# Reordering the prologue of an adaptive-layernorm transformer block: loads, layernorm rows, and the products of h's low part

## What was changed

The identity moves from the head of x to the head of the modulation weights. The first third of the modulation weights is issued second instead of third, and x's second part third. The first projection weights (head 0) are issued after ScalarE's exponential of c, and those of head 1 after x's second part has arrived. There are 10 warm matmuls at the start instead of 13. VectorE does batch 0's normalised rows before batch 1's variance, and copies the modulation out and scales batch 0's right half before it goes on to batch 1's root and rows. ScalarE rounds batch 0's h before it touches the second head's weights. On TensorE, batch 1's transposes come after the first four products of batch 0, and in the first two chunks the products with h's low part of both batches come last. VectorE's statistics of tiles 4 to 7 come behind both low parts.

```diff
@@ -56,10 +56,11 @@
 PAIR_W = 2 * 2 * KT * DH + KT * 2 * DH + 2 * D
 
 
-HEAD = P + KT * B
-
-
-WARM, WARM_ROWS = 13, 3
+HEAD = KT * B
+THIRD = KT * 2 * D
+
+
+WARM, WARM_ROWS = 10, 3
 
 
 def adaln_block_kernel(nc, x, wattn, wffn, wmod, mask, out):
@@ -78,9 +79,11 @@
 
 
         x_all = sb("x_all", [P, HEAD + NT * D])
-        ident, cT_row = x_all[:, 0:P], x_all[:, P:HEAD]
+        cT_row = x_all[:, 0:HEAD]
         x_sb = x_all[:, HEAD:HEAD + NT * D].rearrange("p (t d) -> p t d", t=NT)
-        wmod_sb = sb("wmod_sb", [P, 3, KT, 2 * D])
+        wmod_all = sb("wmod_all", [P, P + 3 * THIRD])
+        ident = wmod_all[:, 0:P]
+        wmod_sb = wmod_all[:, P:P + 3 * THIRD].rearrange("p (t k n) -> p t k n", t=3, k=KT)
         mask_sb = sb("mask_sb", [P, REACH + S])
 
         silu_c = sb("silu_c", [P, 3, KT * B])
@@ -210,7 +213,8 @@
                 sp.dma_start(x_all[:, start:end], x[:, start:end]).then_inc(x_in[n], 16)
 
             def load_wmod(third):
-                sp.dma_start(wmod_sb[:, third, :, :], wmod[:, third, :, :]).then_inc(wmod_in[third], 16)
+                start, end = (P if third else 0) + third * THIRD, P + (third + 1) * THIRD
+                sp.dma_start(wmod_all[:, start:end], wmod[:, start:end]).then_inc(wmod_in[third], 16)
 
             def load(pair, raw, start, width, arrived):
                 sp.dma_start(raw, wattn[:, bass.ds(pair * PAIR_W + start, width)]).then_inc(arrived, 16)
@@ -242,10 +246,11 @@
                 load_ffn(pair)
 
             load_x(0, 0, HEAD + 2 * D)
+            load_wmod(0)
             load_x(1, HEAD + 2 * D, HEAD + 4 * D)
-            load_wmod(0)
-            sp.wait_ge(x_in[0], 16)
+            sp.wait_ge(exp_c, 2)
             load_first_q_k(0, wqk_first)
+            sp.wait_ge(x_in[1], 16)
             load_first_q_k(1, wqk_in)
             sp.wait_ge(wmod_in[0], 16)
             load_x(2, HEAD + 4 * D, HEAD + NT * D)
@@ -545,7 +550,6 @@
             pe.wait_ge(silu_ready, 1)
             modulation_T(bank[7])
             transpose_rows(0, 0)
-            transpose_rows(0, 1)
             keep_warm(WARM_ROWS)
 
             def chunk(c, pair, half, i):
@@ -638,7 +642,8 @@
                     cols = slice(b * S, (b + 1) * S)
                     for k in range(KT):
                         last = pe.matmul(proj_bank[c][:, cols], wqk[w_part][:, 0, c, k, :], hT[h_part][:, k, cols],
-                                         start=w_part == 0 and h_part == 0 and k == 0, stop=h_part == 1 and k == KT - 1)
+                                         start=b == 0 and w_part == 0 and h_part == 0 and k == 0,
+                                         stop=b == 1 and h_part == 1 and k == KT - 1)
                     return last
 
                 for b in range(2):
@@ -646,9 +651,11 @@
                     for c in range(2):
                         products(c, b, 0, 0)
                     if b == 0:
+                        transpose_rows(0, 1)
                         pe.wait_ge(wqk_split, 1)
                     for c in range(2):
                         products(c, b, 1, 0)
+                for b in range(2):
                     pe.wait_ge(hT_ready, b + 1)
                     for c in range(2):
                         last = products(c, b, 0, 1)
@@ -875,9 +882,9 @@
             act.wait_ge(wqk_first, 16)
             round_first_qk(0)
             modulate_left(0)
+            round_both(0)
             act.wait_ge(wqk_in, 16)
             round_first_qk(1)
-            round_both(0)
             modulate_left(1)
             round_both(1)
             act.wait_ge(wv_in, 16)
@@ -1020,8 +1027,8 @@
                 for t in range(t0, t0 + n):
                     last = dve.bn_aggr(mv[:, t, :], stats[:, t, :])
                 link(last)
+                dve.tensor_scalar(root[:, 0, t0:t0 + n], mv[:, t0:t0 + n, 1], EPS, None, ALU.add).then_inc(var_ready, 1)
                 dve.tensor_scalar(root[:, 4, t0:t0 + n], mv[:, t0:t0 + n, 0], -1.0, None, ALU.mult)
-                dve.tensor_scalar(root[:, 0, t0:t0 + n], mv[:, t0:t0 + n, 1], EPS, None, ALU.add).then_inc(var_ready, 1)
 
             def root_step(k, t0, n):
 
@@ -1069,19 +1076,18 @@
             dve.tensor_tensor(silu_c[:, 2, :], silu_c[:, 0, :], cT_row, ALU.mult).then_inc(silu_ready, 1)
             dve.wait_ge(x_in[1], 16)
             ln_sums(2, 2)
-            ln_variance(2, 2)
             root_step(0, 0, 2)
             ln_rows(0, 0, 2)
+            ln_variance(2, 2)
+            copy_modT(0, bank[7])
+            modulate_half(0)
             root_step(1, 2, 2)
-            copy_modT(0, bank[7])
             ln_rows(0, 2, 2)
-            modulate_half(0)
             modulate_half(1)
             h_lo(0, 0)
+            h_lo(0, 1)
             dve.wait_ge(x_in[2], 16)
-            ln_sums(4, 2)
-            h_lo(0, 1)
-            ln_sums(6, 2)
+            ln_sums(4, 4)
             ln_variance(4, 4)
 
             def chunk_rest(c, half, i):
@@ -1307,8 +1313,9 @@
     order = _np.array(token_order())
     x = a["attn_hidden_states"][:, order, :].reshape(NT, P, D).transpose(1, 0, 2).reshape(P, -1)
     cT = by_partition(a["c"].T).reshape(P, -1)
-    x = _np.concatenate([_np.eye(P, dtype=_np.float32), cT, x], axis=1)
-    wmod = by_partition(a["wmod"]).reshape(P, KT, 3, 2 * D).transpose(0, 2, 1, 3)
+    x = _np.concatenate([cT, x], axis=1)
+    wmod = by_partition(a["wmod"]).reshape(P, KT, 3, 2 * D).transpose(0, 2, 1, 3).reshape(P, -1)
+    wmod = _np.concatenate([_np.eye(P, dtype=_np.float32), wmod], axis=1)
 
 
     q, k = order[:, None], order[None, :]
```

## The program it belongs to

```python
# x: (4, 256, 256); c: (4, 256); wmod: (256, 1536); 16 heads of 128; FFN 1024 wide
mod = (silu(c) @ wmod).reshape(4, 6, 1, 256)
sa, ca, ga, sb, cb, gb = (mod[:, i] for i in range(6))
ga = (2 * (ga >= 0) - 1) * maximum(abs(ga), 0.25)      # gb likewise
h = layernorm(x) * (1 + ca) + sa
x = x + ga * attention(h)       # q, k, v = h @ Wq, h @ Wk, h @ Wv; scores * 128**-0.5 + mask
                                # (|i-j| < 32, or i < 16, or j < 16); softmax; @ v; @ Wo
h = layernorm(x) * (1 + cb) + sb
x = x + gb * ((silu(h @ w_gate.T) * (h @ w_up.T)) @ w_down.T)
```

## The kernel as it stood

| | us |
|---|---|
| time, median of 3 runs (lowest to highest) | 393.02 (391.02 to 393.05) |
| time of the profiled execution | 392.68 |
| span of the profiled execution | 390.9 |
| TensorE busy | 380.9 (97% of the span) |
| VectorE / ScalarE / GpSimd busy | 247.7 / 204.8 / 198.5 |
| first matmul of the third chunk starts | 15.42 |

### One profiled run, no edit

The page is one execution under the profiler, slowest core; times in us unless marked ns, Lnnn a source line. Parts: engine busy times, 40 slices in busy tenths (PEclk is TensorE's granted clock), DMA queues, the critical chain, the costliest instruction groups (busy, mean ns, idle before and its releaser), DMA issues.

```text
span 390.9 us, 8423 instructions
## 1 busy us (share of the span) xinstructions
PE 380.9 (97%) x2744; PEld 353.0 (90%) x2744; DVE 247.7 (63%) x750; ACT 204.8 (52%) x548; POOL 198.5 (51%) x314
## 2 busy tenths in 40 slices
PE   8999999999999999999999999999998799999996
PEld 6869999989999999999999999999997799999886
DVE  5756666666666666666666666666768867362623
ACT  2556555555555555655555555555555735542420
POOL 2437874554366346435653554366479647422430
PEclk9899999999999999999999999999999999999999
DMA  6800106011210300030103001200100000000001
GB/s 235 293 1 1 29 3 223 8 29 30 92 27 0 112 9 27 0 121 0 27 0 121 0 27 21 99 27 0 40 2 1 2 3 0 2 29 0 28 2 54
DMA packets 7091, 16.80 MB, mean 43 GB/s; under 512 B 792, under 2 KB 1952, under 8 KB 6944
## 3 DMA queue, kind: packets, MB, share of 16 engines
q1 hardware_dynamic: 7072, 16.56, 12.8%
HBM read 15.50 MB, written 1.06 MB: 42 GB/s over the span
## 4 chain that ended last, share of the span: by engine, by line
PE 87%; POOL 6%; DVE 3%; ACT 2%; issue 2%; POOLq 0%; DVEq 0%; ACTq 0%
PE bank L203 25%; PE bank L204 25%; PE bank L205 25%; PE bank L531 2%; PE bank L597 2%; PE bank L600 2%; PE bank L598 2%; POOL acc L387 1%; POOL qkT_lo L484 1%; POOL x_all L388 1%; PE bank L599 1%; PE bank L640 1%; PE bank L515 1%; DVE wmod_sb L1251 1%; PE bank L539 1%
## 5 line engine op out<-in xcount | busy, mean ns | idle before, releaser
L902 ACT ACTIVATE prob<-prob,nmax 128x176 f32<-128x176 f32 (+1 forms) x128 | 59.9, 469 | 83.1 <-DVE nmax L1108 83.1
L311 POOL TENSOR_TENSOR prob<-prob,rinv 128x176 f32<-128x176 f32 x64 | 30.7, 480 | 117.2 <-DVE rinv L1116 117.2
L1122 DVE TENSOR_TENSOR pT_lo<-bank,pT_hi 128x432 fp32r<-128x432 f32 x64 | 38.9, 607 | 29.0 <-ACT pT_hi L908 28.8
L203 PE MATMUL bank<-hT_hi,wqk_hi 128*128 128x512 f32 x124 | 51.7, 417 | 0.0
L1096 DVE TENSOR_TENSOR qkT_lo<-bank,qkT_hi 128x512 fp32r<-128x512 f32 x64 | 43.7, 684 | 9.4 <-ACT qkT_hi L895 9.4
L205 PE MATMUL bank<-hT_hi,wqk_lo 128*128 128x512 f32 x124 | 48.6, 392 | 0.0
L204 PE MATMUL bank<-hT_lo,wqk_hi 128*128 128x512 f32 x124 | 48.5, 391 | 0.0
L908 ACT ACTIVATE pT_hi<-bank 128x432 fp32r<-128x432 f32 x64 | 33.9, 530 | 22.9 <-PE bank L600 22.9
L895 ACT ACTIVATE qkT_hi<-bank 128x512 fp32r<-128x512 f32 x64 | 38.0, 596 | 11.1 <-PE bank L205 8.3
L1108 DVE CUSTOM_DVE_ANT_0 prob<-bank,mask_sb 128x176 f32<-128x176 f32 (+1 forms) x128 | 43.6, 378 | 0.3
L1116 DVE RECIPROCAL rinv<-rsum 128x2 f32<-128x2 f32 x64 | 10.6, 166 | 45.3 <-ACT prob L902 45.2
(11 more groups left out here) (143 smaller groups left out, 1191.6 us busy)
## 6 DMA issues: line engine op xcount, KB each, us to landing
wqk_raw<-in_wattn SPq DMA_DIRECT2D x7, 512.0 KB, 4.2
wffn_raw<-in_wffn SPq DMA_DIRECT2D x8, 384.0 KB, 3.2
wv_raw<-in_wattn SPq DMA_DIRECT2D x8, 256.0 KB, 4.4
wo_raw<-in_wattn SPq DMA_DIRECT2D x8, 256.0 KB, 2.7
wmod_sb<-in_wmod SPq DMA_DIRECT2D x3, 512.0 KB, 5.3
gates_bc<-gates_scratch SPq DMA_DIRECT2D x1, 1024.0 KB, 4.6
out<-acc SPq DMA_DIRECT2D x8, 128.0 KB, 1.9
wqk_raw<-in_wattn SPq DMA_DIRECT2D x2, 256.0 KB, 3.6
```

Of the source, the lines that this page charges most:

```text
L203: pe.matmul(psum, a_hi, b_hi, start=first, stop=False)
L311: pool.tensor_tensor(prob[:, r, 0, 0:REACH], prob[:, r, 0, 0:REACH], rinv[:, r, 0:1].broadcast_to([P, REACH]), ALU.mult)
L902: act.activation(p, p, ACT.Exp, bias=nmax[:, i % 2, t:t + 1], scale=-1.0, accum_out=rsum[:, i % 2, t:t + 1]).then_inc(exp_done, 1)
L1122: dve.tensor_tensor(lo, pT_bank[:, 0:S + REACH], f(hi), ALU.subtract).then_inc(pT_lo, 1)
```

## On the chip

The kernel now needs 0.89% more time.

The changed kernel takes 395.5 us (median of 6 runs, 394.59 to 395.72) against 391.94 us (6 runs, 391.01 to 393.05): ratio 1.0089, 95% interval 1.0068 to 1.011, so 3.6 us slower. The profiled execution took 395.56 us.

What follows compares the result with a forecast made beforehand. From 15.4 us on, TensorE was taken to bound the kernel, so the sum was the third chunk's start at 15.42 us; batch 1's chain limited the gain to 0.6 to 1.0 us, 0.6 counted: 392.3 us, range 390.8 to 393.5.

Steps and rivals of the forecast that it cites:

- a third chunk 0.6 us earlier: TensorE's third chunk, started at 15.42 us before: 0.6 to 1.0 us is the most to gain, 0.6 us counted.
- the sum: The time at which TensorE's third chunk starts, 15.42 us before; an earlier start there comes off the end.
- the warm rows would end near 5.8 us and the modulation near 7.5: TensorE's start: warm rows end near 5.8 us instead of 7.1, modulation near 7.5 instead of 8.8, if its weights have arrived.
- Batch 0's rounded h, forecast 1.2 us earlier: With batch 0's rows moved ahead, its rounded h comes near 9.75 us instead of 10.98; most does not reach the end.
- For batch 1 the prediction: Batch 1's rounded h stays near 12.5 us; GpSimd's second weight subtraction ends at 14.4 to 14.8 instead of 14.61, bounding the gain.
- the clock would rise no earlier: First products at half clock until shortly before 14 us; as many small matmuls and gaps precede them, so no earlier rise.
- The other side: Late transposes and held weights, or half clock some 3 us longer: TensorE loses 1 to 1.5 us, 394.3 us; slower 0.05.
- Three warm matmuls fewer: At TensorE's start, three warm matmuls dropped at 0.445 us each, so the warm rows end earlier.

## Looking back

### Why the prediction was wrong

The forecast was 392.3 us (390.8 to 393.5) from a third chunk 0.6 us earlier. In the profiled execution it came 3.2 us later, and the kernel took 395.5 us against 391.94. There are two causes, and neither was in the sum:

1. **The new orders of the engines: about +2 us.** The new orders of TensorE, VectorE and ScalarE with ten warm matmuls, put into the kernel before with its old loads, took 394.07 us against 391.96 (ratio 1.0054, interval 1.0032 to 1.0075). In the changed kernel TensorE transposes batch 1's rows behind four products that wait for batch 0's rounded h. These transposes started at 12.54 us instead of 9.83; that is 2.7 of the 3.2 us. With the rows of x padded, so that x came in time, they still started at 11.17. In the changed kernel TensorE did not wait for batch 1's rows: they were done at 11.96 instead of 9.78, but 0.58 us ahead of the transposes. The rows are late because VectorE does its operations in the program's order: the change puts the scaling of batch 0, which waits for TensorE, ahead of batch 1's root steps and rows, which need nothing of it. So there are two obstacles at the same place. With TensorE's order put back in the changed kernel it took 394.04 us against 393.89 with the new one (rows of x padded in both), as TensorE then idled 1.95 us for the rows. With nothing but the order of VectorE and ScalarE changed in the kernel before, it took 394.63 us against 392.17 (1.0057, 1.0032 to 1.0083): batch 1's rows ended at 10.82, TensorE idled 1.94 us, and the third chunk came at 17.26 us instead of 15.42. TensorE's new order alone was not run.
2. **The row pitch of x in DRAM: about +1.5 us.** Moving the identity out of x shortens its rows' pitch from 8736 to 8224 bytes. The new loads alone took 393.43 us against 391.96 (1.0035, 1.0018 to 1.0051); with the rows padded back to 8736 bytes and the loads otherwise new, 392.47 against 392.17 (1.0004, 0.9984 to 1.0024). In the whole change the padding brought the landing of x's first part from 4.0 to 2.7 us after its issue, and the time from 395.5 to 393.89 us. The Trainium skill, "DMA: Bandwidth & Descriptors", section "Latency and other measured facts", tells of copies between DRAM tensors that slow down at row pitches of large powers of two, and recover with a padding of a few KiB but not with 192 bytes; it calls aliasing of memory channels an inference. This kernel's loads from DRAM point the same way at a much smaller pitch: 157 GB/s from 2.5 to 3.5 us with a pitch 32 bytes over 8 KiB, 324 with 544 bytes over it. Two pitches do not show that nearness to a power of two is the reason, and what in the memory causes it no run here shows.

The orders alone and the loads alone add up to 3.6 us, as measured for the whole. The 2.5 us of VectorE's and ScalarE's order alone are no term of that sum: with TensorE's old order batch 1's rows hold TensorE up, in the changed kernel they do not.

The steps of the prediction, one by one:

- That the warm rows would end near 5.8 us and the modulation near 7.5 assumed silu(c) by 5.3 us, as before. The warm rows did end there, but x and c came at 4.78 us instead of 3.71, silu(c) at 6.40, and the modulation ran from 6.45 to 8.40. This step failed by the pitch: the prediction took the landing time of x's first part from the trace of before without asking what the new layout does to its rows. With the pitch padded the modulation did start at 5.74.
- Batch 0's rounded h, forecast 1.2 us earlier, near 9.75 us, was missed for the same reason (11.47 in the whole change); with the padded pitch it ended at 10.10 us, 0.9 earlier than before. The mechanism was right in part, but it does not set the end: batch 0's h now only decides when the four products ahead of batch 1's transposes start.
- For batch 1 the prediction had the rows near 10.3 us, the rounded h near 12.5, the low part near 13.3 and GpSimd's second weight subtraction done by 14.4 to 14.8, as before. This step failed most. It saw that batch 1's chain bounds the gain, but not that the reorder makes it start later: its rows came at 11.96, its rounded h at 14.98, its low part at 15.70, and the subtraction ended at 17.06. Even with x in time the rows came at 10.61, and the subtraction ended at 15.69, 1.1 us later than before. What was left out is the four products that now stand ahead of the transposes: with x in time they ran from 10.15, the transposes from 11.17, and the rounded h was done 2.44 us later, at 13.61. A link that bounds the gain bounds it downward as well.
- That the clock would rise no earlier held, but was priced at nothing. Before, it was full from shortly before 14 us; in the profiled execution of the changed kernel it stayed at 0.50 until near 18.9, so all 24 first products ran at half rate. The last sixteen of them took 3.58 us; with x's second part loaded ahead of the modulation weights they started at nearly the same time (14.87 against 15.03), took 2.11 us at the full clock, and the third chunk came at 16.98 instead of 18.61. So the half clock is worth about 1.5 us in that execution. It does not explain the whole: with four more warm matmuls ahead of and among the products these ran faster from 13.8 us on, TensorE then waited 0.73 us for batch 1's h, and the third chunk still started at 17.70. The other executions of the changed kernel had other mean clocks (0.99 to 0.999) and were no more than 1 us faster.
- The other side (late transposes and held weights, or a further stretch at half clock, 394.3 us) was given a chance of 0.05 for slower by over 0.5%, and much of it happened: the transposes were late and the clock stayed at half. Only the held weights did no harm (with the old pitch the new loads cost nothing). What it missed is that the transposes' lateness does not hang on the loads alone: with x in time they still start at 11.17 us instead of 9.83.
- Three warm matmuls fewer: alone 392.12 us against 392.17, no difference, as the modulation then waited 1.06 us for its weights. Whether they matter together with TensorE's new order was not tested. The two profiled executions with a mean clock of 0.999 (the new orders with the old loads, and the added warm matmuls) had a modulation of 3.55 and 3.41 us, where the others had 1.84 to 2.36. Three of the six executions of the changed kernel had that mean (0.998 to 0.999); no execution of a kernel with 13 warm matmuls or with TensorE's old order had it.

Left open: how the 2 us of the engines' orders divide. The trace of the changed kernel puts the delay at TensorE's place for batch 1's transposes, but undoing that alone gained nothing. TensorE's new order with the old order of VectorE was not tried in any kernel.

### What to carry to other kernels

On an engine that does its operations in the program's order, moving an operation forward moves everything behind it back by the operation's wait, not only by its duration: ask for each operation that was passed over who waits for it. When two engines' orders were changed, undoing one may show nothing, because the other holds up the same place. When data are packed differently in DRAM, the rows' pitch of every tensor that shrank or grew is part of the change; compare GB/s and landing times per load before explaining the compute. And when an estimate says that one chain bounds the gain, work that chain out in the new order, term by term, before calling it unchanged.

### What the runs showed of the hardware that was not expected

- A load of 128 rows of 2080 bytes took 4.0 us at a row pitch of 8224 bytes and 2.7 us at 8736, in the same place of the same queue; with the engines' old orders it took 4.1 and 3.1 us.
- The same program differed by 3 us from run to run: with the added warm matmuls, ten runs lay at 392.5 to 392.6, 393.6 to 393.8 and 395.4 to 395.7 us, with a mean granted clock of 1.0, 0.996 and 0.999. The sixteen modulation matmuls took 2.08 us in the profile with the padded pitch and 3.41 us in the one with the added warm matmuls, over 1 us more before the first product. The granted clock reads 1.00 for that stretch in both profiles, so there the durations tell the rate and that column does not. "TensorE: Matmul & The Clock Gate" of the Trainium skill, Part 1, says that the throttled state is the default and activity releases it; the durations of the warm matmuls at the start agree, starting about 0.44 us apart against 0.23 for the same width after 19 us.
